# Where the probabilities are transposed in a cross-attention block: behind the heads of the step, with one output chunk ahead of the values

**Profiler page.** The page is one execution under the profiler, slowest core; times in us unless marked ns, Lnnn a source line. Parts: engine busy times, 40 slices in busy tenths (PEclk is TensorE's granted clock), DMA queues, the critical chain, the costliest instruction groups (busy, mean ns, idle before and its releaser), DMA issues.

```text
span 185.3 us, 6778 instructions; the slowest of 8 cores (183.9 to 185.3 us)
## 1 busy us (share of the span) xinstructions
PE 177.3 (96%) x2858; PEld 147.9 (80%) x2858; DVE 138.1 (75%) x282; ACT 124.1 (67%) x233; POOL 73.5 (40%) x127
## 2 busy tenths in 40 slices
PE   6799999999999999999999999999999799999993
PEld 6778668777778877777777877788888587899993
DVE  1669768987776699877766998777679999756561
ACT  3466797877775778867767778676577576854540
POOL 2399993264444035654400264520000842055000
PEclk9999999999999999999999999999999999999999
DMA  5994255100000000000000000000000000000102
GB/s 94 243 302 138 80 172 149 68 5 4 0 4 4 0 4 4 0 4 4 2 4 0 5 4 0 4 4 0 4 4 0 5 4 4 0 4 0 56 2 60
DMA packets 3822, 6.67 MB, mean 36 GB/s; under 512 B 560, under 2 KB 1968, under 8 KB 3792
## 3 DMA queue, kind: packets, MB, share of 16 engines
q1 hardware_dynamic: 3648, 6.23, 11.8%
q10 hardware_dynamic: 144, 0.01, 0.1%
HBM read 5.71 MB, written 0.52 MB: 34 GB/s over the span
## 4 chain that ended last, share of the span: by engine, by line
PE 63%; DVE 12%; issue 7%; POOL 7%; ACT 4%; POOLq 0%
PE proj_ps L663 11%; PE proj_ps L664 9%; PE proj_ps L665 9%; PE scores_ps L729 7%; PE heads_ps L756 5%; PE turn_ps L743 5%; PE heads_ps L813 4%; PE sum_ps L663 3%; POOL z L325 3%; PE sum_ps L665 3%; PE sum_ps L664 3%; DVE row_max L553 3%; POOL h_lo L332 2%; DVE probs L556 2%; ACT probs L441 2%
## 5 line engine op out<-in xcount | busy, mean ns | idle before, releaser
L447 ACT ACTIVATE heads_hi<-heads_ps 128x512 fp32r<-128x512 f32 x32 | 19.1, 598 | 25.3 <-PE heads_ps L756 25.2
L553 DVE TENSOR_REDUCE row_max<-scores_ps 128x8 f32<-128x512 f32 x32 | 22.0, 689 | 13.1 <-PE scores_ps L729 13.1
L562 DVE TENSOR_REDUCE row_sum<-probs 128x8 f32<-128x512 f32 x32 | 21.9, 683 | 12.0 <-ACT probs L441 11.4
L729 PEld LDWEIGHTS scores_ps<-keys,queries 64*64 64x64 f32 x1024 | 17.9, 134 | 11.1 <-issue 7.8
L566 DVE TENSOR_TENSOR probs<-probs,row_inv 128x512 f32<-128x512 f32 x32 | 23.2, 724 | 1.1
L314 POOL TENSOR_TENSOR var_eps<-mean_var,eps_sb 128x2 f32<-128x2 f32 (+1 forms) x8 | 1.6, 199 | 55.3 <-DVE mean_var L531 55.3
L573 DVE TENSOR_TENSOR heads_lo<-heads_ps,heads_hi 128x512 fp32r<-128x512 f32 x32 | 21.8, 681 | 2.2 <-ACT heads_hi L447 2.2
L556 DVE TENSOR_TENSOR probs<-scores_ps,row_max 128x512 f32<-128x512 f32 x32 | 22.1, 692 | 1.1
L430 ACT ACTIVATE queries<-proj_ps 128x512 f32<-128x512 f32 x32 | 18.9, 594 | 6.0 <-PE proj_ps L665 5.8
L441 ACT ACTIVATE probs<-probs 128x512 f32<-128x512 f32 x32 | 20.0, 624 | 4.0 <-DVE probs L556 4.0
L430 ACT ACTIVATE keys<-proj_ps 128x512 f32<-128x512 f32 x32 | 18.9, 593 | 5.4 <-PE proj_ps L665 5.1
(11 more groups left out here) (118 smaller groups left out, 409.9 us busy)
## 6 DMA issues: line engine op xcount, KB each, us to landing
wo_raw<-in_wo SPq DMA_DIRECT2D x2, 512.0 KB, 6.4
wk_raw<-in_wk SPq DMA_DIRECT2D x2, 256.0 KB, 5.7
wq_raw<-in_wq SPq DMA_DIRECT2D x2, 256.0 KB, 6.7
wv_raw<-in_wv SPq DMA_DIRECT2D x2, 256.0 KB, 7.2
wq_raw<-in_wq SPq DMA_DIRECT2D x1, 512.0 KB, 3.7
wp_raw<-in_wp SPq DMA_DIRECT2D x1, 512.0 KB, 5.6
out_y<-xs SPq DMA_DIRECT2D x8, 64.0 KB, 1.6
c_raw<-in_ctxT SPq DMA_DIRECT2D x1, 384.0 KB, 9.2
```

The costliest lines, as they stand in the source:

```text
L553: dve.tensor_reduce(top, sc, AX_X, ALU.max).then_inc(max_done, 1)
L562: dve.tensor_reduce(row_sum[:, s % 2, :], e, AX_X, ALU.add).then_inc(norm_sum_done, 1)
L729: mm = pe.matmul(scores_ps[c * SEQ:(c + 1) * SEQ, r, (2 * j + b) * SEQ:(2 * j + b + 1) * SEQ], queries[rows, chunk, cols], keys[rows, chun ...
```

**Starting point.**

| what | value |
|---|---|
| time before, median of 3 (lowest to highest) | 188.29 us (187.86 to 188.57) |
| the profiled execution: its own time, its span | 187.06 us, 185.3 us |
| spans of the 8 cores | 183.9 to 185.3 us |
| TensorE busy (granted clock 1.00) | 177.3 us (96%) |
| VectorE busy, ScalarE busy | 138.1 us (75%), 124.1 us (67%) |
| waits of TensorE from 30 to 150 us | 0.8 us in 3 for the copy of transposed probabilities, 0.6 us in 1 for the probabilities |
| start of the scores in two steps in a row (one chunk each) | 48.19 us, 52.71 us |
| ScalarE's copy of transposed probabilities, mean | 596 ns |

**Reference program.**

```python
DIM, HEADS, DHEAD, CTX_DIM = (128, 16, 64, 96)
def _attn(x, ctx, Wq, Wk, Wv, Wo, bo):
    q = (x @ Wq).reshape(b, n, HEADS, DHEAD)      # n = m = 64 tokens per sequence
    k = (ctx @ Wk).reshape(b, m, HEADS, DHEAD)
    v = (ctx @ Wv).reshape(b, m, HEADS, DHEAD)
    sim = jnp.einsum('bihd,bjhd->bhij', q, k) * DHEAD ** (-0.5)
    attn = jax.nn.softmax(sim, axis=-1)
    out = jnp.einsum('bhij,bjhd->bihd', attn, v).reshape(b, n, INNER)
    return out @ Wo + bo
h = _ln(x, g1, be1); x = _attn(h, h, Wq1, Wk1, Wv1, Wo1, bo1) + x
h = _ln(x, g2, be2); x = _attn(h, context, Wq2, Wk2, Wv2, Wo2, bo2) + x
h = _ln(x, g3, be3); y = h @ Wp + bp
a, gate = (y[..., :FF_HID], y[..., FF_HID:])
x = a * jax.nn.gelu(gate, approximate=False) @ W2 + b2 + x
```

**Patch.**

`OUT_AT` has chunks at steps 5 to 10, 13 to 18, 21 to 26, and from 29 on. `EARLY_TURN` is thus steps 6 to 10, 14 to 18 and 22 to 26: 15 of the 32. In these, TensorE turns the probabilities of step s-1 directly behind the heads of step s-2, then does the two projection units, one output chunk, the values, and the second chunk where there is one (steps 9, 10, 17, 18, 25, 26). ScalarE copies the turned probabilities directly behind the high parts of the heads, ahead of the first projection copy and the exponential. No work is added or left out.

```diff
--- before.py
+++ after.py
@@ -109,6 +109,9 @@
 
 DUO_HEADS = {(HALVES - 2, 0): LAST_STEP + 2, (HALVES - 1, 0): LAST_STEP + 4, (HALVES - 2, 1): LAST_STEP + 6,
              (HALVES - 1, 1): STEPS}
+
+
+EARLY_TURN = [s for s in range(2, LAST_STEP + 6) if s in OUT_AT and s - 1 in OUT_AT]
 
 
 SUM_TURN_AT = {11: 0, 19: 1, 27: 2}
@@ -475,6 +478,8 @@
             for s in range(STEPS):
                 if s >= 2:
                     heads_high(s - 2)
+                if s in EARLY_TURN:
+                    probsT_copy(s - 1)
                 if s in LN_TURN_AT:
                     h_raw_out(LN_TURN_AT[s])
                 units = next_units(s)
@@ -485,8 +490,9 @@
                     h_high(LN_TURN_AT[s])
                 for unit in units[len(units) // 2:]:
                     proj_copy(unit)
+                if s >= 1 and s not in EARLY_TURN:
+                    probsT_copy(s - 1)
                 if s >= 1:
-                    probsT_copy(s - 1)
                     proj_copy(("v", s, None, None))
                 if s + 1 in SUM_TURN_AT:
                     sum_copy(SUM_TURN_AT[s + 1])
@@ -828,16 +834,23 @@
                 scores(s)
                 if s >= 2:
                     heads(s - 2)
+                if s in EARLY_TURN:
+                    turn(s - 1)
                 if s in SUM_TURN_AT:
                     sum_turn(SUM_TURN_AT[s])
                 if s in LN_TURN_AT:
                     ln_turn(LN_TURN_AT[s])
                 for unit in next_units(s):
                     proj(unit)
+                chunks = OUT_AT.get(s, [])
+                before = 1 if s in EARLY_TURN else 0
+                for chunk in chunks[:before]:
+                    output(*chunk)
+                if s >= 1 and s not in EARLY_TURN:
+                    turn(s - 1)
                 if s >= 1:
-                    turn(s - 1)
                     value(s)
-                for chunk in OUT_AT.get(s, ()):
+                for chunk in chunks[before:]:
                     output(*chunk)
 
             sum_turn(LAST)
```

**Effect.** Run time went down by 0.61%.

| | before | after |
|---|---|---|
| median (lowest to highest), 9 runs each | 188.57 us (187.86 to 189.17) | 187.64 us (186.25 to 189.23) |
| ratio to before, with its 95% interval | | 0.9939 (0.9911 to 0.9967) |
| spans of the 8 cores in the profiled execution | 183.9 to 185.3 us | 183.7 to 187.4 us |
| median over the cores: start of scores of step 6 to start of scores of step 31 | 115.69 us | 114.68 us |

The kernel is 0.6% faster, 0.9 us by the medians and 1.15 us by the ratio. The ratios leave out slow executions, in which the cores of one die are longer at a lower clock or the time is over 1.5% above the fastest: of after the one with 189.23 us. That is the profiled one: its core 0 took 187.4 us, because the scores of step 0 started at 14.86 us (12.4 to 12.9 on the other cores) and what follows the scores of step 31 took 31.7 us (30.1 to 30.6).

What follows compares the result with a forecast made beforehand. The prediction took TensorE, busy without a gap, to bound the 15 changed steps. A saving of 0.9 us (0.06 a step) less 0.2 us for waits gave minus 0.7 us: 187.6 us, range 186.8 to 188.7 us.

Steps and rivals of the forecast that it cites:

- sum of 0.7 us: Over the 15 changed steps: 0.9 us saved in TensorE's row, less 0.2 us for a few waits.
- The likeliest outcome named: Whole kernel's time: within 0.5% of before, chance 0.56; faster by over 0.5% had 0.34, slower 0.10.
- TensorE is busy without a gap in the changed steps: In the 15 changed steps TensorE has no gap, so only the cost of its own row of work counts.
- The slow start of a split product is paid once instead of twice, 0.06 us a step: Transposes cost 0.39 us behind the heads against 0.45 between products: 0.06 us saved a step, 0.9 us over 15.
- ScalarE's extra copy delays the exponential by 0.5 us, 0.15 us remain, a few waits cost 0.2 us: Probabilities ready at 53.6 instead of 53.08, wanted at 53.8; some one-chunk steps may wait, 0.2 us off the gain.
- The strongest way to slower, the transposes wait 0.2 us in nine steps: After changed one-chunk steps the turn waits, 1.8 us in all, ending at 189.2 us; slower by over 0.5%: 0.10.

**Why the prediction was right, and where it was not.**

The forecast was 187.6 us with a range from 186.8 to 188.7, and the kernel took 187.64 us, ratio 0.9939. The direction and the time hold, but its sum of 0.7 us has three errors that partly cancel against the 1.01 us measured from the scores of step 6 to those of step 31: 0.4 us of a filled wait was missed, 0.3 us too much was put down to the slow start, and 0.2 us was held back for waits that did not come. That the time itself came within 0.1 us is in part luck: the forecast was taken from 188.29 us, the median of three runs of before, and the median of nine was 188.57. The likeliest outcome named was a change within 0.5%; the ratio says 0.61% faster (0.33% to 0.89%), the two medians 0.49%, so on which side of 0.5% it fell is not decided.

**The main cause, as measured.** In 15 of the 32 attention steps the four transposes of the probabilities moved from behind the projections to behind the heads, and one output chunk moved ahead of the values. TensorE bounds these steps, and the change takes time out of TensorE's own row in two places, about half each. (1) In steps 14 and 22 it stood 0.2 us, right behind the heads, until GpSimd had finished the low part of the layer norm; the transposes now fill that hole: the steps went from 4.72 to 4.48 us and from 4.71 to 4.48 us. With the change in these two steps alone the stretch from step 6 to step 31 was 0.47 us shorter. (2) In the other thirteen steps the transposes moved from between two split products (each three 512-column matmuls of high and low parts) to behind the fp32 heads: 0.04 us a step on average, 0.54 us together. With the change in these thirteen alone the stretch was 0.56 us shorter. The whole change gave 1.01 us there.

**"TensorE is busy without a gap in the changed steps": wrong, and the step of the prediction that failed.** In steps 14 and 22 TensorE started the first projection 0.21 us late, 0.14 us of it plainly idle. Three readings of the trace before showed it: both steps last 4.7 us where their neighbours last 4.5; the chain of waits passes through GpSimd's low part at 75.86 to 77.74 us and again at 113.52 to 115.41; and the first projection starts 0.79 us behind the heads instead of 0.58, on all 8 cores 0.14 or 0.15 us after GpSimd's piece ends. The prediction took one step (48.19 to 52.71) for all fifteen. With the gap it would have added 2 x 0.21 = 0.42 us. The Trainium skill's page "Perfetto Trace Analysis", section "Identifying the Most-Contended Engine", says that matmul busy time is a poor measure of how close TensorE is to its limit, because matmuls are pipelined. This trace agrees: of the 1.01 us won from step 6 to step 31 only 0.33 us had shown as idle. The same in small, busy time from 75 to 79 us, core 4, before and then after:

```profile
75.00:79.00 4.00, 3.85 (x78) 3.02 (x76) 3.43 (x6) 2.98 (x7) 3.14 (x5) 1.00 0.00 0
```

```profile
75.00:79.00 4.00, 4.00 (x82) 3.28 (x81) 3.11 (x6) 3.42 (x8) 2.80 (x5) 1.00 0.00 0
```

The columns are the window, its length, and the busy time and instructions of TensorE, its weight loads, VectorE, ScalarE and GpSimd, then granted clock, DMA share and GB/s. TensorE is 0.15 us short of full in the step that later became 0.24 us shorter. (The counts of matmuls do not measure this: the two windows hold different parts of their steps, 3 transposes in the first and 8 in the second.)

**"The slow start of a split product is paid once instead of twice, 0.06 us a step": right in kind, too large in size.** The two stretches that the prediction compared went from 1.816 to 1.772 us, a saving of 0.044 us; the forecast 0.06 came from rows with two digits. The slow start that is no longer paid is worth 0.10 us, but the transposes hold the row up for 0.41 us behind the heads, where they held it up for 0.35 us between the split products, so 0.06 us goes back. The step as a whole gave 0.03 us at 4.49 (up to 0.06 in others). Thirteen steps gave 0.54 us, not 0.78. That it is the transposes' place and not the chunk's is shown: with the chunk alone moved ahead, the one-chunk step stayed at 4.52 us. The prediction tied the slow start to the fp32 work ahead of it; that is too narrow. With the transposes moved and the chunk left behind the values, a mere wait of 0.15 us for a PSUM buffer caused the same slow start (0.34 us to the next matmul, not 0.23). The Trainium skill's page "TensorE: Matmul & The Clock Gate", section "Step-by-step: what each phase is for", has it that in a stream the drain of one matmul overlaps the fill of the next, and that an isolated one can't hide its drain. That fits the extra 0.11 us; no run here shows which part of the engine it is spent in.

**"ScalarE's extra copy delays the exponential by 0.5 us, 0.15 us remain, a few waits cost 0.2 us": too careful.** The probabilities came 0.40 us later and 0.29 us ahead of the transposes. No wait appeared, and the 0.2 us held back for it was not needed. Without it and with the 0.42 us of steps 14 and 22 the forecast gain would have been 1.3 us, and with 0.04 us a step in place of 0.06 us 1.0 us.

**"The strongest way to slower, the transposes wait 0.2 us in nine steps": did not happen.** The real danger of the move was elsewhere, in two conditions that the prediction never priced. The values wait for ScalarE to empty the buffer of the first projection unit, which the earlier copy of probabilities delays: with the transposes alone moved the kernel took 190.37 us, ratio 1.0154 (1.0115 to 1.0194). And the first output chunk of each second half of the heads (steps 9, 17 and 25) waits for the low part of this step's heads: with the chunk alone moved it took 189.49 us, ratio 1.0108 (1.0070 to 1.0146). Each of the two moves alone loses over 1%; together they gain 0.6%, since the chunk covers the buffer's wait and the transposes cover the chunk's.

**What to carry to other kernels.**

When an engine is full, list the length of every repeated step before costing a reorder of it: a step that is 0.2 us longer than its neighbours may hold a wait, even where the busy share says 96% and the list of waits names no engine for it, and here independent work moved into two such places was worth nearly as much as the saving in the thirteen others. Work that is moved in TensorE's order should be checked against what each neighbour now waits for, the PSUM buffer that must be emptied and the data that it reads: two moves that lose 1% each can be a gain together. In this kernel a stop of the matmul stream was paid twice, as the wait and as a slow start of about 0.1 us behind it.

**What the runs showed of the hardware.**

- Four 128x128 fp32 transposes add 0.39 us behind 64x64 fp32 matmuls and 0.44 us between 512-column split products, counted to the second matmul behind them, some 0.1 us each. One has a duration of 275 ns in before and 281 ns in after, so most of it overlaps the next. The Trainium skill's page "TensorE: Matmul & The Clock Gate", section "Part 4: PE-mode transpose", has about 275 ns for a 128x128 one in a kernel; the duration agrees with this trace, and the cost in a row is the distance of starts.
- The 512-column matmuls of a stream start 0.23 us apart at a granted clock of 1.00. The second one after a stop or after fp32 work starts 0.31 to 0.34 us behind the first.
- In step 5, which no kernel here changes, TensorE stood for up to 1 us in the middle of an accumulation, and the timeline names nothing that it waits for. Timeline of after, core 5:

```profile
36.15 0.39 PE L670 MATMUL proj_ps<-h_lo,wk_hi 128*128 128x512 f32 x1
...
37.52 0.39 PE L671 MATMUL proj_ps<-h_hi,wk_lo 128*128 128x512 f32 x1 [0.98 <-issue]
```

The step took from 4.51 to 5.66 us on the cores of that execution, and 4.52 to 4.58 us on those of before. The size goes with one 16 KB packet of the DMA queue q8, whose kind is `instruction`. Over the 48 cores of the six traces, the two matmuls around this place started 0.23 us apart on the 31 cores where that packet began 2.3 us or more ahead of the first of them, 0.28 us apart on the 4 where it began 2.1 to 2.2 us ahead, and 0.55 to 1.37 us apart on the 13 where it began 1.7 to 0.9 us ahead, on the whole the longer the later it began. So TensorE most likely waits here for the code of its next instructions; no run moved that packet, so this is read from the times and not shown by an experiment. Stalls of this size, on some cores of some executions, are as large as the whole effect studied here, which is why its parts could be told apart in the trace and not in the time.
